# Tile loop of a routed feed-forward stage: weights as the stationary operand, inner values transposed by the multiply

## What was changed

Gate and up take the weights as the stationary operand and the transposed rows as the moving one, so that their results have the inner index on the partitions and the tokens along the row. The 176 inner values are split into 128 and 48, and the weights are laid out in three column blocks: gate 0 to 127, up 0 to 127, and one with gate 128 to 175 and up 128 to 175 at columns 64 to 111. Down takes the product as it is; the transposes of the inner values and their copy on VectorE are gone, and the product is formed in two instructions. The weights of a tile come in two transfers, of 128 rows of 3,968 bytes and 48 rows of 1,024 bytes, 544 KB together in place of 608 KB. On TensorE the transposes of the rows of tile i+2 now stand ahead of down of tile i. The diff is cut where sizes and arguments are only passed on.

```diff
@@ -20,7 +20,8 @@
 HH = HEADS // 2
-IH = I // 2
+IR = I - P
+GU = 2 * P + P // 2 + IR
 KF = T // P
@@ -33,7 +34,9 @@
 FILL = FILL_RESULTS // 4
-WN = KF * 2 * I + 2 * T
+WG = KF * GU
+WN = WG + T
+NP = WN + T
...
@@ -192,12 +195,11 @@
-        W = sb("W", [P, NBUF, WN])
+        W = sb("W", [P, NBUF, NP])
         XR = sb("XR", [P, NBUF, T])
         XT = sb("XT", [P, 2, KF, P])
-        SIL = sb("SIL", [P, 2, I])
-        INT = sb("INT", [P, 2, I])
-        INTT = sb("INTT", [IH, 2, 2, P])
+        SIL = sb("SIL", [P, 2, 2, P])
+        INT = sb("INT", [P, 2, 2, P])
         YR = sb("YR", [P, NBUF, T])
@@ -219,6 +221,11 @@
+        def gup(n):
+            return ps[:, n % 2, :].rearrange("p (k g c) -> p k g c", k=2, g=2)
         def values_of(s, half, first=0):
...
@@ -305,9 +312,13 @@
+            def load_expert(e, n):
+                sp.dma_start(W[:, n, 0:WN], wexp[bass.ds(e, 1), :, :].rearrange("a p n -> (a p) n")).then_inc(w_in[n], 16)
+                sp.dma_start(W[0:IR, n, WN:NP], wtail[bass.ds(e, 1), :, :].rearrange("a p n -> (a p) n")).then_inc(w_in[n], 16)
             def load_weights(i, n):
                 e = sp.value_load(etab[0:1, bass.ds(i, 1)], min_val=0, max_val=E - 1)
-                sp.dma_start(W[:, n, :], wexp[bass.ds(e, 1), :, :].rearrange("a p n -> (a p) n")).then_inc(w_in[n], 16)
+                load_expert(e, n)
@@ -466,7 +477,7 @@
                 act.wait_ge(S["gu_ready"], i + 1)
-                nc.scalar.activation(SIL[:, n % 2, :], ps[:, n % 2, 0:I], ACT.Silu).then_inc(S["sil_ready"], 1)
+                nc.scalar.activation(SIL[:, n % 2, :, :], gup(n)[:, :, 0, :], ACT.Silu).then_inc(S["sil_ready"], 1)
@@ -738,11 +749,9 @@
                 dve.wait_ge(S["sil_ready"], i + 1)
-                v.tensor_tensor(INT[:, n % 2, :], SIL[:, n % 2, :], ps[:, n % 2, I:2 * I], ALU.mult).then_inc(S["int_ready"], 1)
-
-            def copies(i, n, turn):
-                dve.wait_ge(S["it_ready"], i + 1)
-                v.tensor_copy(INTT[:, n % 2, :, :], pav[0:IH, 0:2 * P].rearrange("p (k c) -> p k c", k=2)).then_inc(S["it_copied"], 1)
+                v.tensor_tensor(INT[:, n % 2, 0, :], SIL[:, n % 2, 0, :], gup(n)[:, 0, 1, :], ALU.mult)
+                v.tensor_tensor(INT[0:IR, n % 2, 1, :], SIL[0:IR, n % 2, 1, :], gup(n)[P // 2:P // 2 + IR, 1, 0, :],
+                                ALU.mult).then_inc(S["int_ready"], 1)
@@ -754,7 +763,6 @@
                     i = r * NBUF + n
-                    copies(i, n, r)
                     product(i + 1, n + 1)
@@ -966,39 +974,35 @@
                 pe.wait_ge(S["xt_copied"], i + 1)
-                for k in range(KF):
-                    last = mm(ps[:, n % 2, 0:2 * I], XT[:, n % 2, k, :], W[:, n % NBUF, k * 2 * I:(k + 1) * 2 * I],
-                              start=(k == 0), stop=(k == KF - 1))
+                for block in range(3):
+                    for k in range(KF):
+                        first = k * GU + block * P
+                        n_cols = min(P, GU - block * P)
+                        last = mm(gup(n)[0:n_cols, block // 2, block % 2, :], W[:, n % NBUF, first:first + n_cols],
+                                  XT[:, n % 2, k, :], start=(k == 0), stop=(k == KF - 1))
                 last.then_inc(S["gu_ready"], 1)
-            def inner_t(i, n):
+            def down(i, n, early):
                 pe.wait_ge(S["int_ready"], i + 1)
-                for k in range(2):
-                    last = tr(pav[0:IH, k * P:(k + 1) * P], INT[:, n % 2, k * IH:(k + 1) * IH], ident)
-                last.then_inc(S["it_ready"], 1)
-
-            def down(i, n, early):
-                pe.wait_ge(S["it_copied"], i + 1)
                 if not early:
                     pe.wait_ge(S["y_copied"], i - 1)
-                for k in range(2):
-                    last = mm(pt[:, n % 2, 0:T], INTT[:, n % 2, k, :], W[0:IH, n, KF * 2 * I + k * T:KF * 2 * I + (k + 1) * T], start=(k == 0), stop=(k == 1))
-                last.then_inc(S["y_ready"], 1)
+                mm(pt[:, n % 2, 0:T], INT[:, n % 2, 0, :], W[:, n, WG:WN], start=True, stop=False)
+                mm(pt[:, n % 2, 0:T], INT[0:IR, n % 2, 1, :], W[0:IR, n, WN:NP], start=False, stop=True).then_inc(S["y_ready"], 1)
             def tiles(r):
                 for n in range(NBUF):
                     i = r * NBUF + n
-                    inner_t(i, n)
-                    gate_up(i + 1, n + 1, 16 * (r + 1 + (n + 1) // NBUF))
+                    gate_up(i + 1, n + 1, 32 * (r + 1 + (n + 1) // NBUF))
+                    rows_t(i + 2, n + 2, 16 * (r + 1 + (n + 2) // NBUF))
                     down(i, n, r is 0 and n < 2)
-                    rows_t(i + 2, n + 2, 16 * (r + 1 + (n + 2) // NBUF))
             pe.wait_ge(S["etab_ready"], 1)
             tiles_used = pe.value_load(used[0:1, 0:1], min_val=LEAST_TILES, max_val=TILES)
             pe.wait_ge(S["ysh_ready"], B)
             rows_t(0, 0, 16)
             rows_t(1, 1, 16)
-            gate_up(0, 0, 16)
+            gate_up(0, 0, 32)
             tiles(0)
             with pe.Fori(1, ROUNDS) as r:
                 with pe.If(r * NBUF < tiles_used):
@@ -1035,11 +1039,10 @@
     gate, up, dn = a["L0_ffn_gate_proj"], a["L0_ffn_up_proj"], a["L0_ffn_down_proj"]
-    wgu = np.concatenate([gate, up], 1).transpose(0, 2, 1).reshape(E, KF, P, 2 * I).transpose(0, 2, 1, 3)
-    wd = dn.transpose(0, 2, 1).reshape(E, 2, IH, T).transpose(0, 2, 1, 3)
-    wexp = np.zeros((E, P, WN), np.float32)
-    wexp[:, :, 0:KF * 2 * I] = wgu.reshape(E, P, KF * 2 * I)
-    wexp[:, 0:IH, KF * 2 * I:] = wd.reshape(E, IH, 2 * T)
+    wgu = np.concatenate([gate[:, 0:P], up[:, 0:P], gate[:, P:I], np.zeros((E, P // 2 - IR, T), np.float32), up[:, P:I]], 1)
+    wgu = wgu.transpose(0, 2, 1).reshape(E, KF, P, GU).transpose(0, 2, 1, 3).reshape(E, P, WG)
+    wd = dn.transpose(0, 2, 1)
+    wexp = np.concatenate([wgu, wd[:, 0:P]], 2)
     shw = np.zeros((P, SN), np.float32)
...
```

More of the change, by code:

```diff
@@ L64, in restart, with build @@
         self.n = 0
-def build(nc, x, ctx_in, mask, gx, gf, cst, wsm, bv, eb, wexp, wshared, out):
+def build(nc, x, ctx_in, mask, gx, gf, cst, wsm, bv, eb, wexp, wtail, wshared, out):
     f32, bf16, u32, i32 = mybir.dt.float32, mybir.dt.bfloat16, mybir.dt.uint32, mybir.dt.int32
@@ L231, in build @@
             scattered h_stored filled etab_col etab_row etab_ready
-            xt_ready xt_copied gu_ready sil_ready int_ready it_ready it_copied y_ready y_copied
+            xt_ready xt_copied gu_ready sil_ready int_ready y_ready y_copied
             results_filled stored_ready pool_paused res_ready
@@ L1051 @@
         "cst": cst, "wsm": ws, "bv": a["L0_xattn_bv"].reshape(1, C), "eb": a["L0_ffn_e_bias"].reshape(1, E),
-        "wexp": wexp, "wshared": shw,
+        "wexp": wexp, "wtail": wd[:, P:I], "wshared": shw,
     }
```

## What the kernel has to compute

```python
for Wg, Wu, Wd, w in experts:            # 64 experts, Wg and Wu 176x256, Wd 256x176
    inter = jax.nn.silu(xf @ Wg.T) * (xf @ Wu.T)
    y = y + (inter @ Wd.T) * w[:, None]  # w is 0 for tokens not routed here
```

## Baseline

| | before |
|---|---|
| median of 3 runs | 814.88 us |
| profiled execution, its time | 816.59 us |
| profiled execution, its span | 814.7 us |
| TensorE matmul busy | 594.5 us (73%) |
| VectorE busy | 407.5 us (50%) |
| ScalarE busy | 161.8 us (20%) |
| moved by DMA | 151.13 MB, mean 186 GB/s |
| six stretches of 40 us from 500 to 740 us: DMA busy share | 0.91, 0.91, 0.92, 0.95, 0.96, 0.93 |
| the same: TensorE busy of 40 us | 36.78, 35.75, 36.13, 33.46, 33.94, 35.14 us |
| the same: granted TensorE clock, share of full speed | 1.00 in each |

### Profiler output for the unedited kernel

One profiled execution on the slowest core, in us unless ns is written; L12 is line 12 of the kernel. 1 busy time (PEld: TensorE's weight loads), 2 busy tenths in 40 slices (PEclk: granted clock), 3 DMA queues, 4 the chain that ended last, 5 costly groups with the idle time before them and its releaser, 6 DMA issues.

```text
span 814.7 us, 10244 instructions
## 1 busy us (share of the span) xinstructions
PE 594.5 (73%) x2666; PEld 393.2 (48%) x2666; DVE 407.5 (50%) x1238; ACT 161.8 (20%) x396; POOL 177.2 (22%) x264
## 2 busy tenths in 40 slices
PE   0259587796978879687874968998898888888600
PEld 0118346372744637365462446666555565565400
DVE  6161255856567585666654503333333333333288
ACT  0004113130321313032121112222222221122100
POOL 1050001405032140503214400000043316041240
PEclk9999669597786959679595989999999999999955
DMA  2478605535254553524405258998999999999820
GB/s 94 78 262 282 110 1 98 203 65 172 91 107 169 97 203 64 170 91 93 172 14 193 83 222 267 292 282 277 287 324 320 300 291 326 306 303 304 302 72 33
DMA packets 69471, 151.13 MB, mean 186 GB/s; under 512 B 9393, under 2 KB 43826, under 8 KB 68154
## 3 DMA queue, kind: packets, MB, share of 16 engines
q1 hardware_dynamic: 52786, 98.87, 42.8%
q0 software_dynamic: 15504, 50.87, 16.7%
q10 hardware_dynamic: 1152, 1.05, 0.4%
HBM read 92.53 MB, written 58.23 MB: 185 GB/s over the span
## 4 chain that ended last, share of the span: by engine, by line
PE 34%; DMA 29%; DVE 18%; issue 7%; SPq 6%; ACT 3%; POOL 3%; DVEq 0%; POOLq 0%
DMA YG<-mrows_d 12%; DMA XR<-tok_rows 12%; PE ps L970 10%; PE pt L985 6%; DVE mx L579 6%; PE ps L813 5%; DVE acc L776 4%; PE pav L847 3%; DMA parts_d<-parts 3%; SPq L277 3%; ACT XT L464 3%; PE pj L963 2%; PE pt L832 2%; PE pt L834 2%; DMA ffn_rows<-zeros 1%
## 5 line engine op out<-in xcount | busy, mean ns | idle before, releaser
L970 PE MATMUL ps<-W,XT 128*128 128x352 f32 x356 | 129.7, 487 | 20.4 <-ACT XT L464 19.9
L847 PE MATMUL pav<-PT,YG 128*128 128x256 f32 x512 | 131.2, 405 | 0.0
L579 DVE TENSOR_REDUCE mx<-ps 128x2 f32<-128x512 f32 x128 | 82.6, 687 | 83.2 <-PE ps L813 78.2
L437 ACT ACTIVATE PT<-pt 128x512 f32<-128x512 f32 x128 | 71.2, 595 | 266.8 <-PE pt L834 266.3
L813 PE MATMUL ps<-YG 76*128 76x256 bf16 x256 | 72.3, 397 | 67.7 <-DMA YG<-mrows_d 54.5
L847 PEld LDWEIGHTS pav<-PT,YG 128*128 128x128 f32 x512 | 101.0, 207 | 14.7
L741 DVE TENSOR_TENSOR INT<-SIL,ps 128x176 f32<-128x176 f32 x89 | 30.1, 338 | 155.5 <-ACT SIL L469 155.5
L985 PE MATMUL pt<-W,INTT 88*128 88x256 f32 x352 | 90.5, 378 | 0.0
L970 PEld LDWEIGHTS ps<-W,XT 128*128 128x128 f32 x356 | 60.8, 190 | 60.9 <-ACT XT L464 39.2
L832 PE MATMUL pt<-YG 76*128 76x256 bf16 x256 | 71.7, 308 | 14.9 <-DVE mt L603 14.9
L985 PEld LDWEIGHTS pt<-W,INTT 88*128 88x128 f32 x352 | 66.7, 190 | 23.5
(11 more groups left out here) (165 smaller groups left out, 560.4 us busy)
## 6 DMA issues: line engine op xcount, KB each, us to landing
W<-wexp_dram SPq DMA_DIRECT2D x92, 608.0 KB, 5.3
tok_rows<-zeros POOLq DMA_DIRECT2D x33, 512.0 KB, 7.5
ffn_rows<-zeros POOLq DMA_DIRECT2D x32, 512.0 KB, 4.8
XR<-tok_rows SPq DMA_DIRECT2D x92, 128.0 KB, 4.9
ffn_rows<-YR SPq DMA_DIRECT2D x88, 128.0 KB, 4.7
YG<-parts_d SPq DMA_DIRECT2D x72, 64.0 KB
YG<-parts_d SPq DMA_DIRECT2D x24, 192.0 KB
parts_d<-parts SPq DMA_DIRECT2D x8, 384.0 KB, 2.7
```

What stands on the lines that cost most here:

```text
L437: nc.scalar.activation(PT[:, hp % 2, s, :, :], pt[:, n % 2, :].rearrange("p (h t) -> p h t", h=2), ACT.Exp).then_inc(S["probs_ready"], 1)
L579: v.tensor_reduce(mx[:, tt, 2 * u:2 * u + 2], ps[:, n % 2, :].rearrange("p (h s) -> p h s", h=2), AX.X, ALU.max).then_inc(S["s_used"], 1)
L847: last = mm(pav[:, half * T:(half + 1) * T], Vz[:, s, head, :], PT[:, hp % 2, s, a, :], start=(head % HH == 0 and s == 0), stop=(head % HH ...
L970: last = mm(ps[:, n % 2, 0:2 * I], XT[:, n % 2, k, :], W[:, n % NBUF, k * 2 * I:(k + 1) * 2 * I], start=(k == 0), stop=(k == KF - 1))
```

## A guess before measuring

The two-tile loop through XR's load was taken to bound: 2.45 + 4.1 = 6.55 us, 3.28 us a tile, 0.05 us more than before, 0.08 us with SyncE's fourth transfer. Over 88 tiles 7 us, so 822 us, range 790 to 848 us.

## On the chip

Run time went up by 2.8%.

| | before | after |
|---|---|---|
| median | 814.05 us (808.52 to 816.07, 4 runs) | 835.82 us (833.98 to 839.66, 4 runs) |
| ratio, 95% interval | | 1.0285 (1.0222 to 1.0347) |
| span of the profiled execution | 814.7 us | 837.8 us |
| moved by DMA | 151.13 MB | 145.13 MB |
| DMA busy share, 500 to 540 and 620 to 660 us | 0.91, 0.95 | 0.79, 0.81 |

A forecast was written before the change was run, and what follows sets the result against it.

The forecast's parts named there:

- this loop: Down of tile i-2, issues, landing of XR, transposes, down of tile i: 6.55 us for two tiles; slower 0.54.
- 2.4 to 2.9 us of work a tile: TensorE alone, without inner transposes and the wait for XT, about 0.6 us a tile less.
- The 1.3 to 1.8 us: Gate and up on TensorE, twelve passes: about the same 1.3 us, up to 1.8 us if each weight load shows.
- about 2.8 us a tile: DMA engines: weights fall from 608 to 544 KB of 864 KB a tile, 7% of the DMA work.
- 2.45 us: Loop beside the landing: 1.09 us to issue of W, 0.53 plus 0.53 us to XR's, 0.3 us transposes.
- a landing of 4.1 us: XR from issue to arrival, estimated with a shorter queue; before 3.8 to 7.6 us, median 5.3 us.
- 3.28 us a tile: Tile loop's pace from 6.55 us for two tiles, 0.05 us more than before.
- 0.3 us: Transposes of the rows on TensorE, between the landing of XR and down, within the two-tile loop.
- SyncE's fourth transfer: SyncE's issues, late once a round: raises the added time a tile from 0.05 to 0.08 us.
- a landing of 3.3 us: XR landing quickly with a short queue: loop allows 2.9 us a tile, about 786 us; faster 0.36.

## Review

### Why the prediction was right on the direction and short on the size

**The main cause.** The transposes of the rows of tile i+2 were put ahead of down of tile i. The load of those rows waits for down of tile i-2, and stands behind the tile's weights in SyncE's order. That closes a loop over two tiles: down, issues, landing, transposes, down. In the order of the kernel before, the same load had three tiles of time. The spacing of the tiles went from 3.21 to 3.47 us, 23 us over 88 tiles, and the kernel from 814.05 to 835.82 us. Two runs fix it to this loop. The old kernel with the new order and nothing else took 831.05 us. The new kernel with the rows issued ahead of the weights, all transfers and all of TensorE's work unchanged, took 815.55 us. The forecast had this loop and this direction, with a chance of 0.54 for slower; it had 822 us.

**TensorE was forecast to have 2.4 to 2.9 us of work a tile, and so not to bind.** Right: with the other limits taken away (rows first, store of the results issued by ScalarE) undisturbed tiles follow each other in 2.82 us without a gap, and the kernel took 797.74 us. The 1.3 to 1.8 us for the twelve multiplies of gate and up came out at 1.44 us from their start to that of the transposes.

**With 64 KB less to move a tile, the DMA engines were forecast to allow about 2.8 us a tile, and so not to bind.** Right in that they did not bind: they were 0.79 to 0.87 busy between 500 and 740 us, where they had been 0.91 to 0.96. No run reached 2.8 us a tile in the mean; the fastest had 3.00 us, with the DMA engines 0.90 to 0.95 busy.

**The loop was sized at 2.45 us and a landing of 4.1 us for two tiles, 3.28 us a tile; measured were 3.47 us.** The term that was mis-sized is the 2.45 us. In the chain of waits the part beside the landing is 2.82 us, 0.37 us more. The transposes right after a wait take 0.44 us until down begins, not 0.3 us, and 0.04 us pass before them; the chain of the kernel before already showed 0.45 us for them. And down takes 1.07 us in the chain where it took 0.88 us. Half of 0.37 us a tile is 16 us over 88 tiles. The longer down is the pause before its second multiply, of 48 rows: with that multiply over 96 rows down took 0.88 us again, and the kernel 830.99 us, which is less but not clear of the spread.

**The rest of the turn.** The 4.1 us were an estimate without working, and they came out near by luck. The profile's median of 3.4 us for 500 to 760 us counts only the loads whose arrival is recorded in full; with the last recorded arrival of each of the 75 loads the landing took 3.9 us in the mean, and the longest in the chain of waits 6.46 us. Against the quickest turns the issue of the rows came 0.14 us late in the mean, and down came 0.07 us late behind the landing, part of it by slow clock (below). 2.82 + 3.9 + 0.2 us are the 6.9 us of a turn. The forecast's sum came as near as it did because the landing, assumed 0.2 us too long, hid about half of what the other part lacked.

**SyncE's fourth transfer was forecast to cost 0.03 us a tile by being late once a round.** In the trace the rows were issued 0.14 us late in the mean of a turn of two tiles, 0.07 us a tile. But taking the lateness away gave no time back: with the store of the results moved from SyncE to ScalarE and the rows left behind the weights, the kernel took 835.67 us, the same as with it. A few us would be inside the spread, and what the store costs on ScalarE was not measured. The load of SyncE matters only once the loop is open: with the rows first, SyncE's issues of rows came 2.97 us apart and 3.71 us once in four, 3.16 us a tile and 815.55 us; the same move of the store then gave 797.74 us.

**The strongest way to the other side was a landing of 3.3 us, for 786 us.** The landing took 3.9 us in the mean, as long landings enter the loop in full; and with 2.82 us beside it even 3.3 us would have allowed only 3.06 us a tile. With the loop open and SyncE relieved the spacing from 501 to 750 us was 3.00 us in the mean (83 spacings in 248.8 us), not 2.9 us.

**Keeping the old order would not have saved the change.** The changed kernel with transposes behind down again took 840.13 us: the waits for XR fell to 2.1 us in 200 us, but gate and up then waited 0.47 us for the copy of XT in every tile, and each tile took 3.50 us. So the new order costs time through its loop, and the old one through this wait; what paid was to keep the new order and open the loop.

### What to carry to other kernels

When a consumer is moved ahead in an engine's order, count over how many tiles the loop closes that goes through its load: buffer free, issue, landing, use, buffer free. Four buffers gave only two tiles of cover here. The small load stood behind the large one; issuing the small, early-needed load first gave back 20 us. Its buffer was also released by a later step (down) than the one that had last read it (the transposes); what an earlier release would give was not tried. After the first limit is taken away, look for the queue that issues the loads: it was the next limit, at 3.16 us a tile, and moving one transfer in four to another engine gave 18 us more.

### What was not expected of the hardware

**A multiply of 48 rows between multiplies of 128 rows costs two pauses.** The weight loads of the 48-row multiply and of the one after it each came after 0.33 us of idle time; with 96 rows (48 of them zero) both pauses were gone. The Trainium skill, page TensorEngine Tiling (Array Packing), section Key Properties, says that "Changing tiling mode (not just tile) drains the TensorE", and its section Available Configurations lists modes of 128, 64 and 32 rows. The trace agrees as far as it goes: 48 rows fit the 64-row mode, 96 rows and the 88 of the kernel before do not, and only 48 showed the pauses of 0.33 us. In which mode the 48-row multiply ran is not shown.

**Slower clock came behind waits of TensorE.** TensorE in the timeline of the changed kernel, 594 to 614 us:

```profile
602.68 0.44 PE L971 MATMUL pj<-cs,XR 128*128 128x128 f32 x2 [1.78 <-DMA XR<-tok_rows]
602.96 0.60 PE L990 MATMUL pt<-W,INT 128*128 128x256 f32 x2
603.49 0.99 PE L991 MATMUL pt<-W,INT 48*128 48x256 f32 x2
604.41 2.91 PE L982 MATMUL ps<-XT,W 128*128 128x128 f32 x12
```

Its windows of 4 us around it (busy of PE, PEld, DVE, ACT, POOL, then granted clock, DMA share, GB/s):

```profile
600.00:604.00 4.00, 2.22 (x15) 1.47 (x13) 0.58 (x2) 0.77 (x2) 3.08 (x4) 0.97 1.04 368
604.00:608.00 4.00, 4.00 (x19) 3.26 (x17) 0.65 (x2) 0.64 (x2) 1.46 (x2) 0.60 0.95 292
608.00:612.00 4.00, 4.00 (x25) 2.99 (x26) 1.78 (x6) 0.67 (x3) 0.00 (x0) 1.00 0.80 251
```

After a stretch with TensorE busy for 2.22 of 4 us the granted clock fell to a mean of 0.60, and gate and up took 2.91 us in place of 1.59 us, at the lower of the clock's two levels, 1.2 GHz, for most of it. The same is seen near 636, 748 and 776 us. The share of full clock that was missing in seven such windows of 4 us around the four places adds up to 2.1 windows, so at most about 8.5 us of the loss lie in the slow clock; it came only where TensorE had waited. The kernel before with nothing but the new order had it too, a mean of 0.96 in three stretches of 40 us from 580 to 700 us. The kernel before had a granted clock of 1.00 in all stretches from 500 to 740 us, and so had the run of 797.74 us.
